# The qkv products of two chunks issued ahead of a whole convolution instead of between its halves

### What is the reference?

```python
qkv = conv2d(x, w_qkv)                                  # 256 -> 768 channels
agg = conv2d(qkv, w_dw, padding=2, groups=768)          # 5x5 depthwise
agg = conv2d(agg, w_pw, groups=96)                      # 8 -> 8 channels a group
out = relu_linear_att(concatenate([qkv, agg], axis=1))
out = conv2d(out, w_proj)                               # then batch norm
...
x = x + mixer(_ln_c(x))
t = t + experts(_ln_t(t))                               # the expert of the largest logit, with a capacity
```

### Which lines change?

In chunks 0 and 4 the qkv products of the next chunk (1 and 5) are issued before the convolution of the chunk; they stood between its two halves before. In chunks 1 and 2 they stay between the halves, and the products of chunk 4 stay behind the convolution of chunk 3. On the DMA queue the spill of chunk 5 is issued ahead of the first four stores of convolved q of chunk 4, which stood ahead of it before.

```diff
     for t in range(NCHUNK):
         if t + 1 == NCHUNK:
             ph["fold"](0)
+        if t in (0, FIRST_Q):
+            ph["qkv"](t + 1)
         ph["conv"](t, 0)
         if t + 1 == NCHUNK:
             ph["fold"](1)
-        if t + 1 < NCHUNK and t + 1 != FIRST_Q:
+        if 0 < t < FIRST_Q - 1:
             ph["qkv"](t + 1)
         ph["conv"](t, 1)
...
                     if t_ == FIRST_Q + 1:
                         hold(sp, zfill, 16 * NFILL)
+                    spill(t_)
                     if sends_q:
                         for p in range(NPAIR // 2):
                             q_away(t_ - 1, p)
-                    spill(t_)
                     for p in range(NPAIR // 2):
                         regroup(t_, p)
```

### What did one profiled run look like?

The page is one execution under the profiler, slowest core; times in us unless marked ns, Lnnn a source line. Parts: engine busy times, 40 slices in busy tenths (PEclk is TensorE's granted clock), DMA queues, the critical chain, the costliest instruction groups (busy, mean ns, idle before and its releaser), DMA issues. The chain is left out here.

```text
span 6151.2 us, 99062 instructions
## 1 busy us (share of the span) xinstructions
PE 5412.0 (88%) x33380; PEld 4492.1 (73%) x33380; DVE 3536.8 (57%) x5687; ACT 2853.0 (46%) x4642; POOL 2421.7 (39%) x1947
## 2 busy tenths in 40 slices
PE   6978898898998989889899798887999999999975
PEld 4766676776676777667667677766888888888864
DVE  4546556555655755655565565555666666666642
ACT  2333343433433434343344343435667666666742
POOL 2332432432333243243243323413655555556540
PEclk8999999999999999999899999998999999999986
DMA  5863324324323333332332432323444444444329
GB/s 162 244 188 102 122 92 129 119 77 140 130 96 127 104 108 114 121 113 95 125 126 82 134 109 87 129 86 134 156 148 150 159 156 151 152 157 134 114 90 399
DMA packets 481569, 824.33 MB, mean 134 GB/s; under 512 B 53181, under 2 KB 342022, under 8 KB 479104
## 3 DMA queue, kind: packets, MB, share of 16 engines
q1 hardware_dynamic: 424064, 698.98, 34.9%
q0 software_dynamic: 39680, 86.67, 4.3%
q10 hardware_dynamic: 17408, 33.56, 1.4%
HBM read 510.92 MB, written 331.11 MB: 137 GB/s over the span
## 5 line engine op out<-in xcount | busy, mean ns | idle before, releaser
L566 POOL TENSOR_TENSOR toep<-dwt,pwt 128x512 f32<-128x512 f32 x512 | 681.6, 1338 | 954.8 <-PE V L721 925.6
L1425 PE MATMUL H<-rowt,w 128*128 128x512 f32 x3408 | 842.1, 404 | 66.5 <-ACT hid L1494 58.1
L1425 PEld LDWEIGHTS H<-rowt,w 128*128 128x128 f32 x3408 | 647.2, 193 | 238.6 <-ACT hid L1494 79.1
L1437 PE MATMUL Y<-w,hid 128*128 128x256 f32 x6816 | 820.0, 280 | 0.0
L1437 PEld LDWEIGHTS Y<-w,hid 128*128 128x128 f32 x6816 | 807.5, 188 | 0.1
L721 PE MATMUL V<-conv_hi_a,toep_hi_a 128*128 128x256 f32 x2048 | 625.3, 305 | 130.6 <-issue 77.7
L666 PE MATMUL G<-xn,wq 128*128 128x512 f32 x1536 | 677.8, 598 | 13.2 <-ACT xn L908 11.8
L721 PE MATMUL V<-conv_in,toep_hi_a 128*128 128x256 f32 x2048 | 598.8, 292 | 0.0
L666 PEld LDWEIGHTS G<-xn,wq 128*128 128x128 f32 x1536 | 288.5, 191 | 356.4 <-issue 338.9
L721 PEld LDWEIGHTS V<-conv_hi_a,toep_hi_a 128*128 128x128 f32 x2048 | 399.2, 195 | 162.4 <-issue 154.1
L1384 POOL TENSOR_TENSOR res<-res,val 128x1024 f32<-128x1024 f32 x71 | 301.9, 4252 | 383.0 <-DVE val L1530 381.5
(11 more groups left out here) (206 smaller groups left out, 11627.9 us busy)
## 6 DMA issues: line engine op xcount, KB each, us to landing
spill<-grid SPq DMA_DIRECT2D x192, 578.0 KB, 2.8
conv_in<-spill SPq DMA_DIRECT2D x384, 289.0 KB, 4.8
w1s<-in_w SPq DMA_DIRECT2D x71, 1024.0 KB
w2s<-in_w SPq DMA_DIRECT2D x71, 1024.0 KB, 5.9
xt<-in_x SPq DMA_DIRECT2D x128, 512.0 KB, 3.8
slots<-q SPq DMA_DIRECT2D x81, 536.0 KB, 10.4
rows<-slots SPq DMA_DIRECT2D x71, 536.0 KB, 3.6
q_rows<-qe SPq DMA_DIRECT2D x128, 256.0 KB, 2.3
```

The lines of the kernel that those rows point to most:

```text
L566: nc.gpsimd.tensor_tensor(matrices(n // 2)[0][:, n % 2, :, :].rearrange("p q (c s) -> p q c s", c=8), dwt[:, t_ % 2, g, :].rearrange("p (q ...
L1425: last = mm(Hb[f % 4][:, :], w1[par][hw][:, k, 128 * f:128 * f + 128], rowt[par][hx][:, k, :], start=k + hw + hx == 0, stop=k + hw == 2)
L1437: last = mm(Yb[i][:, 256 * (j % 2):256 * (j % 2) + 256], hid[par][hh][:, f, 128 * j:128 * j + 128], w2[par][hw][:, f, :], start=f + hh + h ...
```

### How long did it take before?

| | before |
|---|---|
| time, median of 3 runs | 6154.21 us (6145.57 to 6160.24) |
| the profiled execution's own time | 6153.06 us |
| its span | 6151.2 us |
| TensorE busy | 5412.0 us, 88% |
| VectorE busy | 3536.8 us, 57% |
| ScalarE busy | 2853.0 us, 46% |
| GpSimd busy | 2421.7 us, 39% |
| mean granted TensorE clock | 0.947 |

### Faster or slower?

The kernel with the change takes 6064.55 us (median; 6053.68 to 6072.83), against 6156.22 us before (median of four runs; 6145.57 to 6160.24). The two medians as they stand lie 92 us apart, at the edge of that interval.

What follows compares the result with a forecast made beforehand. TensorE was taken to set the pace where the change acts. Filled waits (4.5 and 4.1 us) and clock (2.5 us) give about 11 us an image, less 1.5 us: 9.5 us times 8, 76 us; predicted 6078 us, range 6050 to 6122 us.

Steps and rivals of the forecast that it cites:

- The waits are filled: Ahead of chunks 0 and 4: moved products gain 4.5 us and all 4.1 us of TensorE's waits an image.
- The clock comes back: Behind the waits of chunks 0 and 4: most of the lost clock returns, 2.5 us an image together.
- The take-off of 1.5 us an image for the lost pause: Mid-chunk in chunks 0 and 4: without the splitters' pause some waits for split matrices grow, costing 1.5 us an image.
- the fill and the clock: At chunk 0: 4.5 us from filling its wait, plus its part of 2.5 us clock gain for both places.
- The waits that the prediction expected to grow: TensorE's waits for split matrices, 31.1 us in 21 places before; some should grow without the mid-chunk pause.
- The strongest way to the other side: Later pairs of both chunks, 64, wait 2.5 us each: 160 us lost against 88 gained, about 6226 us; slower 0.08.

### Why was the prediction right, and where two of its steps missed?

The prediction gave 6078 us and a sum of 76 us; measured were 6064.55 us and 81 us. The direction was right, and so was its ground: TensorE set the pace where the change acts, and filling its waits moved the end. That the sum came out so near the measurement is luck, because two misses offset each other.

The main cause of the outcome is the move at chunk 4 together with the earlier spill of chunk 5. With these alone changed the kernel took 0.9906 of the time before, 58 us less; with the move at chunk 0 alone it took 0.9989 (0.9977 to 1.0001), about 7 us less and not clear of none. The two add up to 65 us; what is missing from 81 us lies within the intervals of these runs.

- **The waits are filled: right.** The prediction said that three windows run at once ahead of chunk 0, that the copy of VectorE then holds TensorE for about 2.5 us, and that chunk 4's wait is covered wholly. In image 1 TensorE waited 1.99 us ahead of chunk 0, where it had waited 6.98 us (about 2.4 us in the mean of images 1 to 7), and not at all ahead of chunk 4, where it had waited 4.07 us.
- **The clock comes back: right at chunk 4, not at chunk 0.** The prediction gave 2.5 us an image for both places together. In image 1 the granted clock of chunk 4's stretch rose from a mean of 0.93 to 1.00, the upper of its two levels (2.4 GHz), now that TensorE no longer stands idle for 4.07 us ahead of it, and TensorE's busy time for the same work fell from 41.05 to 38.51 us. Chunk 0's clock rose from 0.93 to 0.97, but its busy time did not fall (43.16 us before, 43.79 us after; 352.6 and 358.6 us in the eight images). There TensorE stands idle for 1.97 us ahead of the last pair now, and over the 5.20 us behind that the granted clock was 0.67 in the mean (the third number from the end of this row). This second drop is part of what the lost pause cost:

```profile
677.70:682.90 5.20, 5.17 (x31) 5.20 (x32) 3.11 (x5) 0.05 (x1) 1.43 (x2) 0.67 0.02 4
```

- **The take-off of 1.5 us an image for the lost pause: missed, too small.** The products in mid-chunk gave ScalarE and VectorE time to get ahead. With three windows ahead and five kept in mid-chunk, chunk 0's stretch shortened by 45 us in eight images, or 5.7 us each, which is about what the prediction gave for the fill and the clock. With all eight ahead it shortened by 13 us in the profile of the change, and by 21 and 22 us in those of two other kernels with that order at chunk 0 (one had the move at chunk 0 alone, one all but the new order of the queue): 1.6 to 2.8 us each. So chunk 0 paid back about 3 to 4 us an image, of which about 0.7 us is no loss of the pause: the first wait of images 1 to 7 was 1.7 us in the mean with three windows ahead, and 2.4 us with eight. In image 1 its last pair waited 1.97 us for split matrices, against 0.44 us with the pause, and the clock fell once more behind that wait. Chunk 4 paid back 0.9 us an image (364.7 us in eight images with all ahead, 357.8 us with three). The waits that the prediction expected to grow, 31.1 us in 21 places, fell to 20.5 us, because chunk 5's first pair waits less (0.90 us in image 1, 2.53 us before).
- **A term left out: the order of the DMA queue.** The prediction did not name the moved spill of chunk 5, so it stood at nothing. Chunk 5 became 25.8 us shorter in the eight images, 3.2 us each. With the old order in the queue and all else changed, the ratio was 0.9953 instead of 0.9868: with the products ahead, 52 us of the 81 us hang on that one line. In the profiles 39 us of this were lost at chunk 4 and 12 us at chunk 5. Products issued early do not help what follows when their spill still stands behind stores that wait for the convolution; ScalarE then waits for the regrouped input, and the matrices that it should split next wait behind it.

An image then gives 1.6 us at chunk 0, 4.4 us at chunk 4 and 3.2 us at chunk 5, or 9.3 us with the digits kept, where the prediction summed 9.5 us from other parts. The strongest way to the other side, long waits in every later pair of both chunks, did not come: in chunk 4 of image 1 the later waits were 1.25, 1.32 and 1.31 us, at every second pair (1.03 and 1.31 us before).

How chunk 0's last pair comes to wait is visible in the timelines of ScalarE and VectorE after the change, image 1:

```profile
672.35 1.11 ACT L888 ACTIVATE ktf<-T 128x256 f32<-128x256 f32 x2 [2.43 <-PE T L735]
...
673.83 1.06 ACT L926 ACTIVATE toep_hi_a<-q 128x1024 fp32r<-128x1024 f32 x1
...
675.56 2.07 DVE L1120 TENSOR_TENSOR toep_lo_a<-q,toep_hi_a 128x1024 fp32r<-128x1024 f32 x1
```

ScalarE copies the transposes of an earlier pair before it splits the next matrices, and waited 2.43 us for TensorE to make them; the split then went through two engines and ended at 677.6 us, and TensorE started at 677.73 us. Why it is this pair and not an earlier one was not tested.

### What carries over to other kernels?

Work moved into a wait has to be counted together with what it leaves: a pause that looks like an interruption may be what lets slower helpers get ahead, and here three windows ahead with five in the middle gained as much (0.9861) as all eight ahead with a reordered queue (0.9868); the two together were not run. When a producer moves earlier, move the transfers that depend on it in their queue as well, since an engine or a queue that takes its work in order keeps everything behind one late transfer waiting: with the old order in the queue one late input held ScalarE for 6.30 us in image 1, and TensorE for 3.92 us through the work behind it.

### What did the runs show of the hardware?

VectorE's split of a 128x1024 matrix tile (L1118 before) took about 1.2 us or, but for one of 4.0 us, 1.6 to 2.1 us. In the trace before, the 69 of them during which GpSimd's elementwise products ran for less than 30% of the time took 1.22 us in the mean, none over 1.23 us. The 209 that GpSimd overlapped for 60 to 90% took 1.67 us in the mean: 78 of them about 1.2 us, the others the longer time. So every slow split had GpSimd beside it, but GpSimd beside it did not make every split slow. The Trainium skill says, in "Advanced Engine Details and Errata", section "GPSIMD Details", that GpSimd shares a read and a write interface with VectorE, which conflicts with VectorE instructions of two SBUF inputs. These splits have two such inputs, and the trace agrees in so far as none was slow without GpSimd. During the split of 2.07 us shown above GpSimd ran for 0.99 us.
